# Rotations of later tiles copied from rows transposed as f32 words, without base products

## The chip, the cores and the metric

The kernel runs on all 8 cores of one Trainium2 chip, each with its own eighth of the batch and no exchange between them. The metric is the device time in microseconds (us) of the slowest core, as a median over runs.

## What is computed

A recommendation model. Each of 2048 samples gathers 39 embedding rows of 16 floats (e: 39 x 16), goes through two CIN layers, and then through a three-layer MLP. Cut to what matters:

```
e = stack([tbl_f[ids[:, f]] for f in range(39)], axis=1)      # (2048, 39, 16)
def cin(h, h0, W, b):
    z = einsum('bhd,bmd->bhmd', h, h0)                        # all pairs of rows, per d
    return relu(einsum('oc,bcd->bod', W, z) + b)
y0 = cin(e, e, W0, b0)            # 39*39 pairs -> 128 rows
nxt, direct0 = y0[:, :64], y0[:, 64:]
direct1 = cin(nxt, e, W1, b1)     # 64*39 pairs -> 128 rows
z = sum(concat([direct0, direct1], axis=1), axis=-1)          # over d: 192 features
y = relu(relu([z, dense] @ W_top1 + b_top1) @ W_top2 + b_top2) @ W_top3
```

All data are f32; each core has 256 samples.

## The kernel before

**Tiles and steps.** The 256 samples are cut into 9 tiles: tiles 0 and 1 of 16 samples, tiles 2 to 8 of 32. A tile has 16 x 32 = 512 columns (d, sample); features lie on partitions. The pairs of features are made by multiplying a fixed operand with rotated copies of the features. A buffer `rots` (two of them, used by even and odd tiles) holds 1 + 20 blocks of 128 rows: the "bent" block (three times the 39 features, shifted) and slots 0 to 19, each one the 39 features rotated by some distance and repeated down the partitions. Layer 0 uses the bent block times slots 0 to 6 (117 rows), layer 1 uses y2 (the first 64 rows of layer 0's output, twice) times slots 0 to 19. A step is two slots: VectorE makes z = slots x factor (`pair_products`), TensorE multiplies z with the weights and accumulates in PSUM (`products`, two matmuls for each slot). VectorE may be `NZ` = 8 steps ahead; TensorE runs `LAG` = 2 steps behind in the order of the program. The order is written out by hand: `schedule()` goes through iterations t = 0 to 8, each with tile t's layer 1 (10 steps) and, in between, tile t+1's layer 0 (4 steps). In iterations 0 to 2 and 4 to 7 these are steps 6 to 9 of 14, in iteration 3 they are 8 to 11. "(4, 6)" is step 6 of iteration 4, there the first layer-0 step of tile 5; "step (7,0,0)" is tile 7, layer 0, step 0.

**From rows to slots.** GpSimd gathers each tile's rows with 10 indirect DMAs of 128 rows of 64 bytes (line 379), paced by steps that VectorE has done (`paces`; the first of tile 7 waits for the z of step (3, 12), the first of tile 8 for that of (4, 8)). Partition 32g + b of a tile has sample b's features 10g to 10g+9. `PREPARE` says for each tile after which step each of three things is done: VectorE's `rests` (two subtractions, lines 727 and 731), between which ScalarE rounds to three bf16 parts (line 568); VectorE's `transpose_parts` (line 741, 32 x 32 blocks, bf16), which puts 3 x 10 part rows per group on partitions; and TensorE's `replicate_base` (lines 407 and 408), two bf16 matmuls with 0/1 matrices that add the parts up to the bent block and slot 0 in PSUM. ScalarE's `base_out` copies both into `rots` (line 584, semaphore `base_made`), and `copy_features` writes the 39 features five times over to HBM by two DMAs of 117 and 78 rows on ScalarE's queue (lines 590 and 591). SP waits until both have landed (`copied`) and then reads slots 1 to 19 from there in 7 DMAs (`RUNS`, line 347; six of three slots, 384 rows of 2 KB, and one of slot 19 with 64 rows), each held back until tile t-2 has used those slots. In tiles 0 to 3 some of the slots are made by TensorE in PSUM instead (`in_psum`, line 417).

**ScalarE's order** is fixed too. In iteration t from 4 on it does `prepare(t+2)` (roundings), `base_out(t+2)`, `copy_features(t+2)`, `layer0_out(t+1)`, `layer1_out(t)`; in iterations 2 and 3 `layer0_out(t+1)` comes before `base_out(t+2)`. ScalarE's queue also has five loads at the start (`first`, `selb0`, `fold`, part of `sels`, `selb`), each of 128 rows. SP loads the MLP's weights (11 DMAs, 1.1 MB) behind tile 6's rotations. The MLP for tiles 0 to 5 runs inside iteration 7, that for the rest at the end.

Of the kernel before, what the change touches and what calls it, by code (L numbers as in the profile page):

```python
# [18 lines left out]

STRIDE = 11  # L20
# [23 lines left out]
           4: ((2, 10), (2, 11), (2, 12)), 5: ((3, 8), (3, 9), (3, 11)), 6: ((4, 5), (4, 6), (4, 8))}  # L44
PREPARE.update({k: ((k - 2, 3), (k - 2, 4), (k - 2, 6)) for k in range(7, NT)})
# [95 lines left out]
def dlrm_cin_program(nc, dense_t, ids, first_row, tables, w0_a, w0_b, b0, w1_all, b1, wt1, bt1, wt2, bt2, wt3, bt2_row,  # L141
# [10 lines left out]
    with ctx:  # L152
# [34 lines left out]
        rows = sb("rows", [128, NT, PER_GROUP * D], f32)  # L187
# [105 lines left out]
        def nth(t):  # L293

            return t // 2 + t % 2

        def rots_in(t, j):
            return run_sems[j][t % 2], 16 * sum(by_dma(k, j) for k in range(t % 2, t + 1, 2))
# [25 lines left out]
        def _(sp):  # L324
# [11 lines left out]

            def rotations(t):
                for j, (lo, hi) in enumerate(RUNS):
                    if not by_dma(t, j):
                        continue  # L340
                    if t >= 3:

                        sp.wait_ge(z_made, number[(t - 2, 1, (hi - 1) // 2)] + 1)
                    r = H1 if lo == HALF_SLOT else 128
                    src = bass.AP(tensor=copies.tensor, offset=t * COPIES * F * COLS + first_copy_row(lo) * cols(t),
                                  ap=[[cols(t), r], [6 * cols(t), hi - lo], [1, cols(t)]])
                    sp.dma_start(rot(t, lo, hi)[0:r], src).then_inc(rots_in(t, j)[0], 16)

            for t in range(1, NT):

                sp.wait_ge(copied[t % 2], 2 * 16 * nth(t))
                rotations(t)
                if t == MLP_LOADS:
                    for tile, src in ((dense[:, :], dense_t), (top1a[:, :], wt1[H1:H1 + L1, :]),
                                      (top1b[H1:128, :], wt1[0:H1, :]), (top1b[0:DENSE, :], wt1[H1 + L1:, :]),
                                      (biast1[:, :], bt1), (top2[:, :, :], wt2.rearrange("(k p) n -> p k n", p=128)),
                                      (biast2[:, :], bt2), (top3[:, :], wt3), (bias_row[:, :], bt2_row),
                                      (identity[:, :], unit),
                                      (top3_row[:, :], wt3_row[0:1, :].to_broadcast([last, N2]))):
                        sp.dma_start(tile, src).then_inc(mlp_in, 16)  # L360
# [7 lines left out]
        def _(pool):  # L368
            pace = paces()
            pool.wait_ge(idx_made, 1)  # L370
            for t in range(NT):
                for j in range(GATHERS[t]):
# [6 lines left out]
                    pool.indirect_dma_start(rows[:, t, j * D:(j + 1) * D], None, tables,  # L379
# [4 lines left out]
        def _(pe):  # L384
# [51 lines left out]
            def mlp_first(run):  # L436
                pe.wait_ge(mlp_in, 16 * MLPS)
                pe.wait_ge(dense_made, run + 1)
                if run:

                    pe.wait_ge(feat0_last, 1)
                    pe.wait_ge(base_made, NT)
# [109 lines left out]
        def _(act):  # L552
# [23 lines left out]
            def base_out(t):  # L576
# [4 lines left out]
                if t >= 3:  # L581
                    act.wait_ge(copied[t % 2], 2 * 16 * nth(t - 2))
# [4 lines left out]
            def copy_features(t):  # L587
# [3 lines left out]
                act.dma_start(copy_rows(t, K0, COPIES * F - K0), base[0:COPIES * F - K0, :]).then_inc(copied[t % 2], 16)  # L591

# [79 lines left out]
            for t in range(2, NT):  # L672
                if t + 2 < NT:
                    prepare(t + 2)
# [4 lines left out]
                if 4 <= t < NT - 2:  # L679
                    base_out(t + 2)  # L680
                    copy_features(t + 2)
                if t + 1 < NT:
                    layer0_out(t + 1)
                if t < 4:
                    base_out(t + 2)
                    copy_features(t + 2)
# [8 lines left out]
        def _(dve):  # L695
            waited = set()

            def pair_products(n):
                t, layer, i = order[n]
                w, r, c = len(chunks(layer, i)), 128 if layer else K0, cols(t)  # L700
                if i == 0:
                    if layer:
                        dve.wait_ge(y0_out, 3 * t + 2)
                    else:
# [16 lines left out]

            def rests(t):
                dve.wait_ge(gathered[t], 16 * GATHERS[t])
# [71 lines left out]
            for t in range(NT):  # L795
# [4 lines left out]
                for p in range(len(steps_of(t))):  # L800
# [4 lines left out]
                    for k in prepared_in(t, p, 1):  # L805
                        transpose_parts(k)
                    if t and p == SUM_AT:
                        sum_over_d(t - 1)
# [96 lines left out]
```

## Time and profile before

| | |
|---|---|
| median of 3 runs | 241.57 us (238.53 to 242.65) |
| the profiled execution: own time | 239.7 us |
| its span on the slowest core, core 3 | 237.9 us |
| spans of the eight cores | 231.7 to 237.9 us |
| TensorE / VectorE / ScalarE / GpSimd busy | 220.0 / 160.9 / 45.3 / 92.5 us |
| HBM read / written | 41.20 / 3.00 MB |

The span is from the first to the last instruction of one core; the time has 1.8 us more around it. Busy times are those of the profiled core. PE is TensorE, DVE VectorE, ACT ScalarE, POOL GpSimd, SP SyncE; a q behind a name is the engine's queue that issues DMAs.

### The profile page before, as it was taken

Reading aid. Unit: us, or ns where it says so; the run is one execution under the profiler, and the core shown is the slowest. Engines: PE = TensorE matmul, PEld = TensorE weight load, DVE = VectorE, ACT = ScalarE, POOL = GpSimd, SP = SyncE. Lnnn points to the kernel's source line nnn. Section 1 sums busy time; section 2 is a strip of 40 time slices with the busy share of each in tenths; the row PEclk is TensorE's granted clock in tenths of the full one; section 3 lists DMA queues with packets and bytes.
Section 4 is the critical chain, followed back from the end, with each engine's and each line's share of the span. In section 5 each row is a group of like instructions: output and inputs, shape, how many; then the busy total and the mean of one; then the engine's idle time right before and its main releaser. Section 6 shows DMA issues by size and latency. Waiting matters only on the chain.

```text
span 237.9 us, 1924 instructions; the slowest of 8 cores (231.7 to 237.9 us)
## 1 busy us (share of the span) xinstructions
PE 220.0 (92%) x633; PEld 106.8 (45%) x633; DVE 160.9 (68%) x181; ACT 45.3 (19%) x85; POOL 92.5 (39%) x84
## 2 busy tenths in 40 slices
PE   0395999999599999999999999999999999999996
PEld 0133677745244434443444344434443664434444
DVE  4077566882936996695769999494969874199212
ACT  2024103303400510106104111211121310310011
POOL 2766456564445588866857981000000000000000
PEclk9999799999799999999999999999999999999999
DMA  6645296269986996995699799989937970000000
GB/s 142 155 79 158 45 230 186 70 100 247 271 285 181 258 325 189 303 349 148 157 251 377 199 306 313 335 201 282 378 117 205 371 240 0 0 0 3 0 0 0
DMA packets 27528, 44.33 MB, mean 186 GB/s; under 512 B 4004, under 2 KB 8729, under 8 KB 27518
## 3 DMA queue, kind: packets, MB, share of 16 engines
q1 hardware_dynamic: 22470, 40.18, 54.7%
q0 software_dynamic: 2560, 0.66, 5.5%
q10 hardware_dynamic: 2488, 3.37, 4.2%
q8 instruction: 5, 0.08, 0.2%
q14 instruction: 5, 0.04, 0.1%
HBM read 41.20 MB, written 3.00 MB: 186 GB/s over the span
## 4 chain that ended last, share of the span: by engine, by line
PE 84%; DMA 7%; DVE 3%; issue 3%; ACT 1%; ACTq 1%; DVEq 0%
PE ps L431 74%; DMA rows<-tables,idx 4%; PE ps L417 3%; DMA selb<-sel_bent 3%; PE ps L485 2%; DVE z L719 2%; PE ps L469 1%; PE ps L453 1%; PE ps L502 1%; PE ps L407 1%; PE ps L408 1%; ACTq L653 1%; PE ps L462 0%; ACT rots L584 0%; DVE rots L793 0%
## 5 line engine op out<-in xcount | busy, mean ns | idle before, releaser
L431 PE MATMUL ps<-z,w1s 128*128 128x512 f32 (+3 forms) x360 | 148.1, 559 | 0.0
L379 POOL DMA_INDIRECT rows<-tables,idx x80 | 92.3, 1154 | 50.7 <-DVE z L719 26.6
L719 DVE TENSOR_TENSOR z<-rots,y 128x1024 f32<-128x1024 f32 (+1 forms) x80 | 87.7, 1150 | 20.7 <-ACT y L600 15.4
L431 PEld LDWEIGHTS ps<-z,w1s 128*128 128x128 f32 (+1 forms) x360 | 67.5, 194 | 72.3 <-issue 66.1
L431 PE MATMUL ps<-z,w0s 117*128 117x512 f32 (+1 forms) x126 | 51.6, 546 | 0.0
L431 PEld LDWEIGHTS ps<-z,w0s 117*128 117x128 f32 x126 | 23.1, 190 | 22.5 <-issue 19.7
L719 DVE TENSOR_TENSOR z<-rots 117x1024 f32<-117x1024 f32 (+1 forms) x20 | 20.9, 1084 | 12.0 <-issue 6.8
L600 ACT ACTIVATE y<-ps,bias 64x512 f32<-64x512 f32 (+1 forms) x18 | 11.4, 634 | 56.6 <-PE ps L431 55.9
L719 DVE TENSOR_TENSOR z<-ps,rots 117x512 f32<-117x512 f32 (+2 forms) x16 | 13.6, 858 | 10.6 <-PE ps L417 9.1
L485 PE MATMUL ps<-top1b 128*128 128x512 bf16 x13 | 5.2, 569 | 10.0 <-DMA selb<-sel_bent 10.0
L760 DVE TENSOR_REDUCE feats<-relus 128x64 f32<-128x1024 f32 (+1 forms) x8 | 13.5, 1687 | 0.0
L584 ACT ACTIVATE rots<-ps 128x1024 f32<-128x1024 f32 (+2 forms) x9 | 8.2, 906 | 27.9 <-PE ps L408 25.5
L417 PE MATMUL ps<-ep,sels 128*128 128x256 bf16 (+1 forms) x48 | 11.5, 317 | 1.4 <-DVE z L719 1.2
L612 ACT ACTIVATE relus<-ps,bias 128x512 f32<-128x512 f32 (+1 forms) x9 | 5.8, 640 | 33.2 <-PE ps L431 33.2
L727 DVE TENSOR_TENSOR rest<-rows 128x160 f32<-128x160 f32 (+1 forms) x9 | 3.7, 412 | 11.8 <-DMA rows<-tables,idx 11.7
L568 ACT ACTIVATE parts<-rows 128x160 bf16<-128x160 bf16 x9 | 4.3, 477 | 30.4 <-DMA rows<-tables,idx 30.4
L719 DVE TENSOR_TENSOR z<-ps,y 128x512 f32<-128x512 f32 x10 | 6.7, 688 | 4.3 <-PE ps L417 2.0
L568 ACT ACTIVATE parts<-rest 128x160 bf16<-128x160 bf16 (+1 forms) x18 | 5.7, 335 | 17.5 <-DVE rest L727 17.3
L771 DVE TENSOR_REDUCE feats<-relus 64x32 f32<-64x512 f32 (+1 forms) x2 | 2.0, 1011 | 9.5 <-ACT relus L612 9.5
L417 PEld LDWEIGHTS ps<-ep,sels 128*128 128x128 bf16 x48 | 4.5, 102 | 8.1 <-issue 4.6
L407 PE MATMUL ps<-ep,selb 128*128 128x512 bf16 (+1 forms) x8 | 2.9, 367 | 4.6 <-DVE ep L741 2.6
L485 PEld LDWEIGHTS ps<-top1b 128*128 128x128 bf16 x13 | 1.6, 129 | 12.4 <-issue 12.2
(52 smaller groups left out, 54.8 us busy)
## 6 DMA issues: line engine op xcount, KB each, us to landing
rots<-copies SPq DMA_DIRECT2D x42, 768.0 KB
rots<-copies SPq DMA_DIRECT2D x6, 384.0 KB
copies<-rots ACTq DMA_DIRECT2D x7, 234.0 KB
rows<-tables,idx POOLq DMA_INDIRECT x80
copies<-rots ACTq DMA_DIRECT2D x7, 156.0 KB
w1s<-w_all SPq DMA_DIRECT2D x1, 896.0 KB
rots<-copies SPq DMA_DIRECT2D x7, 128.0 KB
top<-wt SPq DMA_DIRECT2D x1, 512.0 KB
```

Source lines behind the costliest of these rows:

```text
L379: pool.indirect_dma_start(rows[:, t, j * D:(j + 1) * D], None, tables, bass.IndirectOffsetOnAxis(ap=idx[:, at:at + 1], axis=0))\
L407: nc.tensor.matmul(to[:, 0, 0:cols(t)], selb[:, :], ep_of(t), start=True, stop=True)
L417: last = nc.tensor.matmul(to[:, c, 0:cols(t)], sels[:, s, :], ep_of(t), start=True, stop=True)
L431: last = nc.tensor.matmul(acc(layer, t)[:, 0:cols(t)], weights, z[0:r, n % NZ, c, 0:cols(t)], start=first_step and c == 0, stop=final and ...
L485: nc.tensor.matmul(acc(0, 0), blanks[:, 0:128], blanks[:, 0:512], start=True, stop=True)
L568: made = nc.scalar.activation(to, src, ACT.Copy)
L584: nc.scalar.activation(rots[t % 2][:, 0:n, 0:cols(t)], base_bank(t)[:, 0:n, 0:cols(t)], ACT.Copy)\
L600: nc.scalar.activation(y2[half, t % 2, 0:w], acc(0, t)[0:H1, 0:w], ACT.Relu, bias=bias0[0:H1, :])\
L612: nc.scalar.activation(relus[:, t % 2, 0, 0:cols(t)], acc(1, t)[:, 0:cols(t)], ACT.Relu, bias=bias1[:, :])\
L719: nc.vector.tensor_tensor(z[0:r, n % NZ, 0:w, 0:c], operand, factor.unsqueeze(1).to_broadcast([r, w, c]), ALU.mult).then_inc(z_made, 1)
L727: nc.vector.tensor_tensor(rest(t, 1), rows_by_d(t), upper(t, 0), ALU.subtract).then_inc(rest1_made, 1)
L760: nc.vector.tensor_reduce(feats[:, :, STARTS[t]:STARTS[t + 1]], relus[:, t % 2, :, 0:cols(t)].rearrange("p l (d b) -> p l b d", d=D), mybi ...
```

## The change

Tiles 0 to 4 stay as they are. For tiles 5 to 8 (`DIRECT` = 5) the gathers go into a wider buffer (`wide_rows`, 32 feature places per partition, of which 10 are gathered and the others set to zero once, in iteration 1). VectorE transposes it as f32 words in one instruction (`turn`), so that group g's features stand on partitions 32g to 32g+9 of `turned`. There are no bf16 parts, no roundings and no base products. ScalarE's queue writes the features five times over to HBM by four DMAs, one per group, each with 10 (the last 9) feature rows as the outer and the five copies as the second dimension (`copy_turned`). SP reads slot 0 and the bent block from there too, ahead of the first run. The transpose of a tile is placed at step 9 of iteration 3 (tile 5), step 6 of iteration 4 (tile 6) and step 4 of iterations 5 and 6. New waits: the transpose of tile t waits until the copies of tile t-1 have landed; the first gather of tiles 7 and 8 waits for the transpose of tiles 5 and 6; the first layer-0 step waits for slot 0 and the bent block with the first run.

```diff
--- before.py
+++ after.py
@@ -17,6 +17,7 @@
 GATHERS = [PER_GROUP * w // BT for w in WIDTHS]
 GATHER_AT = [sum(GATHERS[:t]) for t in range(NT + 1)]
 
+DIRECT = 5
 STRIDE = 11
 THIRDS = 3
 K0 = THIRDS * F
@@ -41,8 +42,8 @@
 
 
 PREPARE = {1: ((0, -1), (0, -1), (0, 1)), 2: ((1, 1), (1, 2), (1, 4)), 3: ((2, 0), (2, 1), (2, 2)),
-           4: ((2, 10), (2, 11), (2, 12)), 5: ((3, 8), (3, 9), (3, 11)), 6: ((4, 5), (4, 6), (4, 8))}
-PREPARE.update({k: ((k - 2, 3), (k - 2, 4), (k - 2, 6)) for k in range(7, NT)})
+           4: ((2, 10), (2, 11), (2, 12)), 5: ((3, 9), None, None), 6: ((4, 6), None, None)}
+PREPARE.update({k: ((k - 2, 4), None, None) for k in range(7, NT)})
 
 
 AT_ONCE = GATHER_AT[2]
@@ -184,7 +185,9 @@
         ids_in = sb("ids_in", [128, GATHER_AT[NT]], i32)
         first = sb("first", [128, GATHER_AT[NT]], i32)
         idx = sb("idx", [128, GATHER_AT[NT]], i32)
-        rows = sb("rows", [128, NT, PER_GROUP * D], f32)
+        rows = sb("rows", [128, DIRECT, PER_GROUP * D], f32)
+        wide_rows = sb("wide_rows", [128, 2, 32 * D], f32)
+        turned = sb("turned", [128, COLS], f32)
         rest1 = sb("rest1", [128, D, PER_GROUP], f32)
         rest2 = sb("rest2", [128, D, PER_GROUP], f32)
         parts = sb("parts", [128, 2, D, 32], bf16)
@@ -290,12 +293,15 @@
         def bent_of(t):
             return rots[t % 2][:, 0, 0:cols(t)]
 
-        def nth(t):
-            return t // 2 + t % 2
+        def copies_out(t):
+            return 16 * sum(GROUPS if k >= DIRECT else 2 for k in range(1, t + 1) if k % 2 == t % 2)
 
         def rots_in(t, j):
-            return run_sems[j][t % 2], 16 * sum(by_dma(k, j) for k in range(t % 2, t + 1, 2))
+            return run_sems[j][t % 2], 16 * sum(by_dma(k, j) + 2 * (j == 0 and k >= DIRECT) for k in range(t % 2, t + 1, 2))
+        def row_of(t, j):
+            return (wide_rows[:, t % 2, j * D:(j + 1) * D] if t >= DIRECT else rows[:, t, j * D:(j + 1) * D])
 
         def rows_by_d(t):
             return rows[:, t, 0:GATHERS[t] * D].rearrange("p (j d) -> p d j", d=D)
@@ -334,6 +340,8 @@
             sp.wait_ge(gathered[1], 16 * GATHERS[1])
             sp.dma_start(w1s[:, FIRST_WEIGHTS:C1, :], w1_all[:, FIRST_WEIGHTS:C1, :]).then_inc(w1_in, 16)
 
+            bent_row = F - STRIDE * (THIRDS - 1)
             def rotations(t):
                 for j, (lo, hi) in enumerate(RUNS):
                     if not by_dma(t, j):
@@ -342,13 +350,18 @@
 
                         sp.wait_ge(z_made, number[(t - 2, 1, (hi - 1) // 2)] + 1)
                     r = H1 if lo == HALF_SLOT else 128
+                    if t >= DIRECT and j == 0:
+                        sp.dma_start(rot(t, 0, 1), copy_rows(t, first_copy_row(0), 128)).then_inc(rots_in(t, j)[0], 16)
+                        src = bass.AP(tensor=copies.tensor, offset=t * COPIES * F * COLS + bent_row * cols(t),
+                                      ap=[[STRIDE * cols(t), THIRDS], [cols(t), F], [1, cols(t)]])
+                        sp.dma_start(bent_of(t)[0:K0, :], src).then_inc(rots_in(t, j)[0], 16)
                     src = bass.AP(tensor=copies.tensor, offset=t * COPIES * F * COLS + first_copy_row(lo) * cols(t),
                                   ap=[[cols(t), r], [6 * cols(t), hi - lo], [1, cols(t)]])
                     sp.dma_start(rot(t, lo, hi)[0:r], src).then_inc(rots_in(t, j)[0], 16)
 
             for t in range(1, NT):
 
-                sp.wait_ge(copied[t % 2], 2 * 16 * nth(t))
+                sp.wait_ge(copied[t % 2], copies_out(t))
                 rotations(t)
                 if t == MLP_LOADS:
                     for tile, src in ((dense[:, :], dense_t), (top1a[:, :], wt1[H1:H1 + L1, :]),
@@ -376,7 +389,10 @@
                         pool.wait_ge(w_done, k + 1)
                     elif k >= S0:
                         pool.wait_ge(z_made, pace[k - S0] + 1)
-                    pool.indirect_dma_start(rows[:, t, j * D:(j + 1) * D], None, tables,
+                    if j == 0 and t >= DIRECT + 2:
+                        pool.wait_ge(ep_made, t - 1)
+                    pool.indirect_dma_start(row_of(t, j), None, tables,
                                             bass.IndirectOffsetOnAxis(ap=idx[:, at:at + 1], axis=0))\
                         .then_inc(gathered[t], 16)
 
@@ -439,7 +455,7 @@
                 if run:
 
                     pe.wait_ge(feat0_last, 1)
-                    pe.wait_ge(base_made, NT)
+                    pe.wait_ge(base_made, DIRECT)
                     pe.wait_ge(s_made, run)
                     for m in range(N1 // 128):
                         first_of(run, m)
@@ -579,7 +595,7 @@
 
                     act.wait_ge(z_made, number[(t - 2, 1, 0)] + 1)
                 if t >= 3:
-                    act.wait_ge(copied[t % 2], 2 * 16 * nth(t - 2))
+                    act.wait_ge(copied[t % 2], copies_out(t - 2))
                 n = 2 if t else 1
                 nc.scalar.activation(rots[t % 2][:, 0:n, 0:cols(t)], base_bank(t)[:, 0:n, 0:cols(t)], ACT.Copy)\
                     .then_inc(base_made, 1)
@@ -589,6 +605,15 @@
                 act.wait_ge(base_made, t + 1)
                 act.dma_start(copy_rows(t, 0, K0), base[0:K0, :]).then_inc(copied[t % 2], 16)
                 act.dma_start(copy_rows(t, K0, COPIES * F - K0), base[0:COPIES * F - K0, :]).then_inc(copied[t % 2], 16)
+            def copy_turned(t):
+                act.wait_ge(ep_made, t + 1)
+                for g in range(GROUPS):
+                    lo, hi = PER_GROUP * g, min(PER_GROUP * (g + 1), F)
+                    src = turned[32 * g:32 * g + hi - lo, :].unsqueeze(1).to_broadcast([hi - lo, COPIES, COLS])
+                    to = bass.AP(tensor=copies.tensor, offset=(t * COPIES * F + lo) * COLS,
+                                 ap=[[COLS, hi - lo], [F * COLS, COPIES], [1, COLS]])
+                    act.dma_start(to, src).then_inc(copied[t % 2], 16)
 
             def layer0_out(t):
                 act.wait_ge(w_done, number[(t, 0, S0 - 1)] + 1)
@@ -670,18 +695,17 @@
             base_out(3)
             copy_features(3)
             for t in range(2, NT):
-                if t + 2 < NT:
+                if t + 2 < DIRECT:
                     prepare(t + 2)
                 if t == MLP_T:
                     dense_in(0)
                     mlp_out(0)
                     mlp_out(1)
-                if 4 <= t < NT - 2:
-                    base_out(t + 2)
-                    copy_features(t + 2)
+                if DIRECT <= t + 2 < NT:
+                    copy_turned(t + 2)
                 if t + 1 < NT:
                     layer0_out(t + 1)
-                if t < 4:
+                if t + 2 < DIRECT:
                     base_out(t + 2)
                     copy_features(t + 2)
                 if t == MLP_T:
@@ -701,7 +725,7 @@
                 if i == 0:
                     if layer:
                         dve.wait_ge(y0_out, 3 * t + 2)
-                    else:
+                    elif t < DIRECT:
                         dve.wait_ge(base_made, t + 1)
                 if n in psum_rank:
                     dve.wait_ge(rep_done, psum_rank[n] + 1)
@@ -719,7 +743,18 @@
                 nc.vector.tensor_tensor(z[0:r, n % NZ, 0:w, 0:c], operand,
                                         factor.unsqueeze(1).to_broadcast([r, w, c]), ALU.mult).then_inc(z_made, 1)
 
+            def turn(t):
+                dve.wait_ge(gathered[t], 16 * GATHERS[t])
+                if t > DIRECT:
+                    dve.wait_ge(copied[(t - 1) % 2], copies_out(t - 1))
+                nc.vector.transpose(turned[:, :], wide_rows[:, t % 2, :].rearrange("p (j d) -> p d j", d=D))\
+                    .then_inc(ep_made, 1)
             def rests(t):
+                if t >= DIRECT:
+                    turn(t)
+                    return
                 dve.wait_ge(gathered[t], 16 * GATHERS[t])
                 if t:
 
@@ -804,6 +839,8 @@
                         rests(k)
                     for k in prepared_in(t, p, 1):
                         transpose_parts(k)
+                    if t == 1 and p in (10, 11):
+                        nc.vector.memset(wide_rows[:, p % 2, PER_GROUP * D:32 * D], 0.0)
                     if t and p == SUM_AT:
                         sum_over_d(t - 1)
                     if t == NT - 1 and p == 3:
```

## Rows read from the trace of the kernel before

**Rows 1.** The page: its head, and busy time, share and instructions of each engine.

```profile
span 237.9 us, 1924 instructions; the slowest of 8 cores (231.7 to 237.9 us)
PE 220.0 (92%) x633; PEld 106.8 (45%) x633; DVE 160.9 (68%) x181; ACT 45.3 (19%) x85; POOL 92.5 (39%) x84
```

**Rows 2.** The chain that ended last, in order of time: start us, us, what.

```profile
49.23 10.09 DMA rows<-tables,idx
...
62.65 6.84 PE ps L431 x12
...
82.60 22.71 PE ps L431 x52
...
168.91 0.22 PE ps L407
169.12 0.22 PE ps L408
```

**Rows 3.** Groups of instructions, shapes apart: count, busy us, mean ns, idle before.

```profile
L584 ACT ACTIVATE rots<-ps 128x1024 f32<-128x1024 f32 x7 | 7.2, 1025 | 25.5 <-PE ps L408 25.5
...
L741 DVE STREAM_TRANSPOSE ep<-parts 128x512 bf16<-128x512 bf16 x7 | 4.9, 705 | 0.7 <-ACT parts L568 0.7
...
L568 ACT ACTIVATE parts<-rows 128x160 bf16<-128x160 bf16 x9 | 4.3, 477 | 30.4 <-DMA rows<-tables,idx 30.4
...
L727 DVE TENSOR_TENSOR rest<-rows 128x160 f32<-128x160 f32 x7 | 3.1, 444 | 3.4 <-DMA rows<-tables,idx 3.4
```

**Rows 4.** Timeline of VectorE: start us, us, instructions, idle before them in brackets.

```profile
100.23 0.70 DVE L741 STREAM_TRANSPOSE ep<-parts 128x512 bf16<-128x512 bf16 x1
...
121.01 1.22 DVE L719 TENSOR_TENSOR z<-rots 117x1024 f32<-117x1024 f32 x1 [3.62 <-DMA rots<-copies]
...
143.04 1.83 DVE L719 TENSOR_TENSOR z<-rots 117x1024 f32<-117x1024 f32 x2 [0.50 <-DMA rots<-copies]
...
165.89 4.10 DVE L719 TENSOR_TENSOR z<-rots 117x1024 f32<-117x1024 f32 x4 [2.38 <-issue]
...
185.34 3.49 DVE L719 TENSOR_TENSOR z<-rots 117x1024 f32<-117x1024 f32 x3
```

**Rows 5.** Timeline of ScalarE and its DMA queue.

```profile
108.36 1.39 ACT L600 ACTIVATE y<-ps,bias 64x512 f32<-64x512 f32 x2 [8.81 <-PE ps L431]
...
111.53 0.31 ACTq L590 DMA_DIRECT2D copies<-rots  x1
...
126.20 0.47 ACTq L591 DMA_DIRECT2D copies<-rots  x1
```

**Rows 6.** Timeline of SP's DMA queue, stretches of 2 us.

```profile
114.64 1.42 SPq L347 DMA_DIRECT2D rots<-copies  x3
134.07 2.91 SPq L347 DMA_DIRECT2D rots<-copies  x4
154.56 3.23 SPq L347 DMA_DIRECT2D rots<-copies  x3
177.56 0.90 SPq L347 DMA_DIRECT2D rots<-copies  x2
```

**Rows 7.** Windows: busy us of each engine, PEclk, DMA share, GB/s.

```profile
174.00:180.00 6.00, 6.00 (x16) 2.65 (x15) 3.84 (x5) 2.05 (x3) 0.00 (x0) 1.00 0.14 50
180.00:186.00 6.00, 6.00 (x15) 2.33 (x14) 6.00 (x6) 0.91 (x2) 0.00 (x0) 1.00 0.96 282
186.00:192.00 6.00, 6.00 (x27) 3.85 (x26) 4.87 (x5) 1.25 (x4) 0.00 (x0) 1.00 1.05 397
```

**Rows 8.** DMA queues of the page: packets, MB, share of 16 engines.

```profile
q1 hardware_dynamic: 22470, 40.18, 54.7%
q0 software_dynamic: 2560, 0.66, 5.5%
q10 hardware_dynamic: 2488, 3.37, 4.2%
```

## The prediction

> **What bounds the kernel now.** I read the span and the busy shares first. The eight cores take 231.7 to 237.9 us and the profiled one is the slowest; its TensorE is busy for 92% of it [rows 1]. A share is only an average, so the next view is the chain of waits in order of time. Up to 62 us it also passes through VectorE and a gather of feature rows (10.09 us, for tile 3). From 62.65 us to the last layer it is TensorE alone: products (line 431), the small MLP, and one pair of lines 407 and 408 per tile [rows 2]. What the reader is to see there: time saved on VectorE, ScalarE or a transfer after 62 us is worth nothing in itself, and time lost there costs nothing until VectorE's lead over TensorE is used up.
>
> How large that lead is can be read from VectorE's timeline. It waited for rotated copies at tile 5's first layer-0 step (until 121.01, 3.62 us), at tile 6's third (143.04, 0.50 us) and before tile 7's first (165.89, 2.38 us, which the profile names issue; the reads of tile 7 had been under way since 154.56) [rows 4, 6]. Through all of it the chain has TensorE without a gap. At 165.89 VectorE begins step (7,0,0). TensorE reaches lines 407/408 for tile 8 at 168.91 [rows 2], which the program puts right behind the product of two steps before (7,0,0). So the lead there was 3 to 4 steps, at 1.75 us a step (four products; 52 took 22.71 us [rows 2]) some 5 us.
>
> **The change part by part.**
>
> *Base products gone (tiles 5 to 8).* The pair stands in the chain at 0.22 + 0.22 us [rows 2], and the same view has 0.43 or 0.44 us for each of the other three tiles. Four tiles give 1.74 us, all on the path. What is late next is the following product, which is waiting already. This is the whole of the forecast's gain.
>
> *VectorE.* Per tile it loses two subtractions (the first 0.444 us) and a bf16 transpose of 0.705 us [rows 3]. It gains a transpose of 128x512 f32 words with a strided source, which the trace does not show. Bounds: 0.705 us (the same number of elements) and 1.22 us (the 128x1024 f32 product, twice the elements [rows 4]). I take 0.8, near the same operation. VectorE gets lighter, off the path: nothing. The two memsets of 352 columns at tile 1's steps 10 and 11 cost less than the 512-element transpose each, 0 to 0.7 us, and behind them the chain waits for tile 3's gather until 59.32 [rows 2]: nothing, at worst 1.4 us if that cover were gone.
>
> *ScalarE.* Three roundings (the first 0.477 us) and a copy out of PSUM of 1.025 us go [rows 3]; two DMA issues (0.31 us the first [rows 5]) become four. The issuing now waits for the transpose, and layer0_out(t+1) is queued behind it. For tile 5 the transpose comes at about 101 us, where the old one was (100.23 [rows 4]), and layer0_out(4) runs at 108.36 [rows 5]. From tile 6 on, layer0_out(t+1) needs products of at least three steps behind the transposing one, plus TensorE's lag: 5 to 10 us, for 2 us of issuing. Nothing.
>
> *Added waits.* The transpose of tile t waits for the copies of tile t-1, with all VectorE products queued behind it. The copies of tile 6, issued near 120 and landed 3 to 8 us later (3.1 for tile 5, 7.9 for tile 6 [rows 5, 6]), are there by 128; tile 7's transpose stands eleven steps behind tile 6's at about 138. GpSimd's first gather of tile 7 waits for the transpose of tile 5, of step (3,9), but its pace already holds it for step (3,12); tile 8's waits for step (4,6)'s and is held for (4,8). Nothing.
>
> *Transfers start earlier.* Tile 5's copies are issued at 102 instead of 111.53 [rows 5]: no rounding, no product, no place behind layer0_out(4). They meet tile 4's reads, so I give them 7 us to land (like tile 6's 7.9), and tile 5's reads start at 109 instead of 114.64 [rows 6]. In the same way tile 6's start at about 128 instead of 134.07; tile 7's at 148 to 150 instead of 154.56, as the MLP loads ahead of them on SP move up too; tile 8's at 169 instead of 177.56 [rows 6]. That is a gain of 5 to 8 us for each tile's first read.
>
> *Transfers grow.* Slot 0 (128 rows of 2 KB) and the bent slot (117) add 0.49 MB to the 4.7 MB read per tile. Queue 1 moved 40.18 MB in 54.7% of the span of 16 engines [rows 8]: 19.3 GB/s for each engine, or 106 ns for 2 KB. Single stretches at a share near 1 give 87 ns (397 GB/s at 1.05) to 111 ns (282 GB/s at 0.96) [rows 7]. Spread evenly, the additions are 15 rows per engine, 1.6 us of a period of 23.6 us, and between tile 7 and tile 8 the engines now stand almost still for 6 us (share 0.14 [rows 7]).
>
> But they are not spread evenly. Queue 10 has 2488 packets [rows 8]. Its data are five constant loads of 128 rows and eight pairs of copies of 117 + 78 rows, 2200 in all. The 288 left are one for each share that a DMA is split into if the five loads have 16 shares and the sixteen copies 13 (80 + 208); with 16 throughout it would be 336. So the shares go by the rows: 13 divides 117 and 78. The bent copy reads 3 blocks of 39 rows, and 3 is then the only common split: three engines carry 39 rows each. The new writes split in 10, 10, 10 and 9.
>
> The Trainium skill says this on the page DMA: Bandwidth & Descriptors, section Why a DMA increments its semaphore by 16 and not by 1: a DMA issued by SP or ACT uses as many engines, up to 16, as divide the slowest dimension of both its access patterns. The trace agrees, by the 288 packets; an even split would make the additions 1.6 us per engine, this rule about 5 on three of them.
>
> Per tile the three engines take the 148 rows of before, 8 of slot 0, 39 of the bent slot and up to 20 of the writes (15 before): 215 against 163. At 106 ns that is 22.8 us, and with the gathers (queue 0 has 5.5% of the span for the 80 gathers [rows 8], 1.6 us for ten) 24.4 us against a period of 23.2. They lag 1.2 us a tile, 5 us over four tiles, less than the earlier start and VectorE's lead together. A tile's first step needs slot 0, the bent slot and the first run, 71 rows or 7.5 us where 24 rows took 2.5: the earlier start is given back there, no more. By this ledger tile 6's first step can start at 139, tile 7's at 164 (before 165.89 [rows 4]), tile 8's at 186 (before 185.34 [rows 4], without a wait). No stall of TensorE: nothing, bounded above by rival A and below by nothing, as TensorE has no wait there to lose.
>
> **Sum.** Against the profiled execution: span 237.9 less 1.74 is 236.2 us; with the 1.8 us around the span (its own time is 239.7) 238.0 us, a ratio of 0.993. The three runs of before have a median of 241.57 (238.53 to 242.65), 1.9 us above the profiled one; I apply the ratio to the median: 239.8 us.
>
> **The rivals.**
>
> A. *The three engines with the bent copy set the pace* (slower). Place: the first layer-0 step of tiles 5 to 8. It decides from the time of a row: 215 rows and 1.6 us fill the period of 23.2 us at 100 ns; at 111 ns the lag is 2.3 us a tile. For it: VectorE waits 0.5 to 3.6 us for these copies already now [rows 4]. If writes on ten engines land so late behind queued reads that the earlier start is eaten too, four tiles lose 9 us, VectorE's lead covers some 2, and 7 us stand on top of 239.8: 247 us. Should the bent copy go to a single engine, its 117 rows are 12 us in each tile, and it would be over 260. Against it: when the other engines are idle, the three need not share the memory with them, and 87 ns was reached with all at work. Chance 0.12.
>
> B. *The gain is eaten in part or whole.* The same mechanism short of the point: one or two waits of TensorE at first steps of tiles 5 to 7, 1 to 4 us together, 242 us. For it speaks the ledger's 1 or 2 us of room at tiles 6 and 7. Chance 0.22.
>
> C. *A larger gain.* The stretch up to 62 us, with its gather of 10.09 us [rows 2], varies between cores and runs, and no part of the change acts there. So this needs waits of TensorE behind late reads in the timed runs, which the profiled one does not have and the earlier start removes: 2.5 us of them plus 1.74, and a little luck, 235.5 us. Chance 0.06.
>
> The forecast itself, TensorE without a gap and 1.74 us shorter, has 0.60.
>
> **How the numbers follow.** 239.8 is the forecast's time. Its own spread is that of the runs before, 2 to 3 us either way; the range takes in B and the nearer part of A: 236.8 to 244.5. A measurement of this kernel can't tell less than about 2% from no change, 236.7 to 246.4 us: faster by more 0.06 (C), slower by more 0.12 (A), the rest 0.82.
>
> **What would show it.** In the changed profile the base products of tiles 5 to 8 are gone from a chain that is TensorE's alone from about 62 us on. Queue 10 has 2540 packets (720 for the constants, 4 x 221 for tiles 1 to 4, 4 x 234 for 5 to 8) and queue 1 has 1056 more (245 rows and 19 shares, four times). The f32 transpose takes 0.7 to 1.2 us, and tile 5's reads start near 109 us. Rival A would show as idle TensorE around (5,0,0) to (8,0,0), released by a VectorE product that waited for copies, and perhaps as a lower granted clock behind it. The prediction is wrong if TensorE idles over 1 us in all after 62 us, or if the stretch before 62 us moves.

## The result

The change made the kernel slower: a median of 242.71 us in 10 runs (240.64 to 276.04), against 239.25 us for the kernel before (10 runs, 238.01 to 242.65). The ratio is 1.0132, with a 95% interval of 1.0081 to 1.0184: clear of no change, though under the 2% that the prediction held to be tellable. All ratios here are of fast runs alone; in slow ones, such as that of 276.04 us, the cores of a half of the chip show a lower granted clock.

The prediction had 239.8 us, a ratio of 0.993. It gave a chance of 0.22 to one or two short waits of TensorE, and 0.12 to the rival that made the kernel slower by over 2%. It started from a median of 3 runs, 2.3 us above that of ten, so the ratio is the fair measure: 1.0132 over 0.993, a miss of 2.0%.

The page of the kernel after: head, busy times of the engines, and the DMA queues (packets, MB, share of 16 engines) [rows 1, 8].

```profile
span 241.8 us, 1883 instructions; the slowest of 8 cores (232.1 to 241.8 us)
PE 218.9 (91%) x625; PEld 105.8 (44%) x625; DVE 160.0 (66%) x175; ACT 37.4 (15%) x69; POOL 91.6 (38%) x84
...
q1 hardware_dynamic: 23526, 42.19, 60.0%
...
q10 hardware_dynamic: 2540, 3.37, 4.0%
```

The packets are the forecast's to the last one, 1056 more on queue 1 and 2540 on queue 10: the bent copy is in 3 shares, the writes are in 10, 10, 10 and 9. But queue 1's share rose by a tenth (54.7 to 60.0%) for 5% more bytes.

The chain that ended last, core 7: start us, us, what. It answers [rows 2], where it was TensorE alone from 62.65 us.

```profile
77.86 19.29 PE ps L447 x44
97.15 1.21 DVE z L743
98.36 0.97 DVE turned L751
...
100.80 7.28 DMA copies<-turned
...
108.10 0.33 SPq L354
...
109.37 10.67 DMA rots<-copies
...
120.06 0.04 DVE z L743
...
121.21 1.05 DVE turned L751
...
123.74 8.27 DMA copies<-turned
...
132.03 0.34 SPq L354
...
133.22 10.85 DMA rots<-copies
...
144.09 1.24 DVE z L743
...
151.57 2.97 SPq L373
...
156.56 0.35 SPq L354
...
157.76 13.88 DMA rots<-copies
...
171.66 1.24 DVE z L743
...
173.03 16.92 PE ps L447 x34
```

What the reader is to see: between 97 and 173 us the chain has left TensorE. It goes round a loop, once for each tile: write (7.28 and 8.27 us), first reads (10.67, 10.85 and 13.88 us), the first product on VectorE, the transpose queued behind that product (120.06 to 121.21), the next write. For tile 7 it goes through SP's issuing of the MLP loads (line 373, to 156.5). TensorE is still busy for most of this time, from VectorE's lead; but the loop is now slower than TensorE, uses that lead up, and then sets the pace.

VectorE's timeline on the same core [rows 4] has the waits, in brackets, and the transpose that the forecast bounded at 0.7 to 1.2 us and put at 0.8:

```profile
98.28 1.04 DVE L751 STREAM_TRANSPOSE turned<-wide_rows 128x512 f32<-128x512 f32 x1
...
120.06 1.23 DVE L743 TENSOR_TENSOR z<-rots 117x1024 f32<-117x1024 f32 x1 [6.56 <-DMA rots<-copies]
...
144.09 2.36 DVE L743 TENSOR_TENSOR z<-rots 117x1024 f32<-117x1024 f32 x2 [4.90 <-DMA rots<-copies]
...
171.66 2.36 DVE L743 TENSOR_TENSOR z<-rots 117x1024 f32<-117x1024 f32 x2 [8.25 <-DMA rots<-copies]
```

Who waited behind 62 us, on core 7 (us in total, times, longest), and three windows (busy us of PE, PEld, DVE, ACT, POOL, then PEclk, DMA share, GB/s) [rows 7]:

```profile
DVE z L743 <- DMA rots<-copies: 26.3, 9, 8.2
PE ps L447 <- DVE z L743: 6.2, 4, 2.5
```

```profile
120.00:126.00 6.00, 4.57 (x7) 1.96 (x8) 5.94 (x6) 0.00 (x0) 3.05 (x3) 0.72 0.99 310
...
168.00:174.00 6.00, 3.48 (x8) 1.40 (x7) 2.34 (x2) 0.00 (x0) 0.00 (x0) 0.95 1.05 327
174.00:180.00 6.00, 6.00 (x12) 2.39 (x11) 5.59 (x6) 0.00 (x0) 0.00 (x0) 0.76 1.01 320
```

TensorE's timeline has the two long gaps, at tiles 5 and 7; the other two, 0.24 and 1.26 us, are at tile 4's steps (97.38 and 102.30), ahead of tile 5's reads:

```profile
121.44 2.96 PE L447 MATMUL ps<-z,w0s 117*128 117x512 f32 x4 [2.16 <-DVE z L743]
...
173.03 5.37 PE L447 MATMUL ps<-z,w0s 117*128 117x512 f32 x8 [2.52 <-DVE z L743]
```

TensorE idled 6.2 us, and behind the two long gaps the mean granted clock was 0.72 and 0.76 in stretches of 6 us, that is for part of them 1.2 instead of 2.4 GHz. An estimate of the cost is 0.28 x 6 + 0.05 x 6 + 0.24 x 6 = 3.4 us more, at most, as TensorE idled for a part of the first two. Such a fall doesn't follow every gap: a longer one in a kernel below, core 1 of the one with 39 outermost, was followed by the full clock.

```profile
124.01 1.95 PE L438 MATMUL ps<-z,w0s 117*128 117x512 f32 x4 [2.94 <-DVE z L726]
```

```profile
120.00:126.00 6.00, 3.06 (x8) 1.06 (x7) 3.31 (x4) 0.00 (x0) 1.21 (x3) 1.00 1.03 315
126.00:132.00 6.00, 6.00 (x16) 2.69 (x15) 6.00 (x6) 2.27 (x3) 4.87 (x4) 1.00 1.05 384
```

**A stretch that no early event disturbs.** The cores differ by what happened before 62 us, so I take from each core the time from tile 4's base product (line 407, after 423) to the first matmul of the MLP (453, after 469). TensorE's timelines: the undisturbed stretch of before (core 4), that of the kernel below with all three changes (core 1), and that of the kernel after (core 7).

```profile
76.05 0.38 PE L407 MATMUL ps<-ep,selb 128*128 128x512 bf16 x1
...
179.75 0.43 PE L453 MATMUL ps<-feats,top1b 128*128 128x160 f32 x2
```

```profile
76.22 0.38 PE L423 MATMUL ps<-ep,selb 128*128 128x512 bf16 x1
...
178.19 0.43 PE L469 MATMUL ps<-feats,top1b 128*128 128x160 f32 x2
```

```profile
77.27 0.38 PE L423 MATMUL ps<-ep,selb 128*128 128x512 bf16 x1
...
189.79 0.43 PE L469 MATMUL ps<-feats,top1b 128*128 128x160 f32 x2
```

103.70, 101.97 and 112.52 us. Read the same way, the eight cores of before have 103.7 (three times within 0.01), 103.88, 104.31, 105.16, 105.43 and 106.81 us; after they have 103.99 to 112.52, no core at the floor (the shortest stretch that any core shows). 103.70 less 101.97 is 1.73 us, the forecast's 1.74: four pairs of base products. What was lost against the floor is 2.0 to 10.6 us on the cores of after, and 0 to 3.1 us already on those of before. The time ahead of the stretch did not move: it starts at 75.59 to 82.00 us before and at 75.94 to 80.66 after.

### The profile page after: what moved, and what is told of

Same layout as the page of the kernel before. It is cut to its first block, busy times and chain, and to the rows that moved or that the text cites. A ratio compares the mean times of both kernels' runs of the same rounds, so it can differ in the third digit from the quotient of the medians.

```text
span 241.8 us, 1883 instructions; the slowest of 8 cores (232.1 to 241.8 us)
## 1 busy us (share of the span) xinstructions
PE 218.9 (91%) x625; PEld 105.8 (44%) x625; DVE 160.0 (66%) x175; ACT 37.4 (15%) x69; POOL 91.6 (38%) x84
## 3 DMA queue, kind: packets, MB, share of 16 engines
q10 hardware_dynamic: 2540, 3.37, 4.0%
## 4 chain that ended last, share of the span: by engine, by line
PE 59%; DMA 25%; SPq 6%; DVE 5%; ACTq 2%; issue 2%; ACT 0%; DVEq 0%
PE ps L447 50%; DMA rots<-copies 15%; DMA copies<-turned 6%; SPq L373 4%; DMA selb<-sel_bent 4%; DVE z L743 3%; PE ps L433 3%; PE ps L501 2%; ACTq L616 1%; SPq L357 1%; PE ps L485 1%; PE ps L469 1%; DVE turned L751 1%; PE ps L518 1%; ACTq L678 1%
## 5 line engine op out<-in xcount | busy, mean ns | idle before, releaser
L447 PE MATMUL ps<-z,w1s 128*128 128x512 f32 (+3 forms) x360 | 144.7, 549 | 0.0
L447 PEld LDWEIGHTS ps<-z,w1s 128*128 128x128 f32 (+1 forms) x360 | 66.2, 190 | 71.5 <-issue 65.3
L447 PE MATMUL ps<-z,w0s 117*128 117x512 f32 (+1 forms) x126 | 55.1, 578 | 6.2 <-DVE z L743 6.2
L395 POOL DMA_INDIRECT wide_rows<-tables,idx x40 | 50.4, 1261 | 25.5 <-DVE z L743 17.9
L395 POOL DMA_INDIRECT rows<-tables,idx x40 | 41.0, 1024 | 25.1 <-DVE z L743 12.5
L447 PEld LDWEIGHTS ps<-z,w0s 117*128 117x128 f32 x126 | 24.0, 198 | 32.6 <-issue 28.2
L762 DVE TENSOR_TENSOR rest<-rows 128x160 f32<-128x160 f32 (+1 forms) x5 | 2.0, 390 | 10.9 <-DMA rows<-tables,idx 10.9
L584 ACT ACTIVATE parts<-rows 128x160 bf16<-128x160 bf16 x5 | 2.4, 487 | 22.8 <-DMA rows<-tables,idx 22.8
L630 ACT ACTIVATE relus<-ps,bias 64x512 f32<-64x512 f32 (+1 forms) x9 | 5.7, 635 | 0.2
L600 ACT ACTIVATE rots<-ps 128x1024 f32<-128x1024 f32 (+2 forms) x5 | 4.1, 811 | 6.9 <-PE ps L424 3.8
```

Of the source, the lines that this page charges most:

```text
L395: pool.indirect_dma_start(row_of(t, j), None, tables, bass.IndirectOffsetOnAxis(ap=idx[:, at:at + 1], axis=0))\
L447: last = nc.tensor.matmul(acc(layer, t)[:, 0:cols(t)], weights, z[0:r, n % NZ, c, 0:cols(t)], start=first_step and c == 0, stop=final and ...
L600: nc.scalar.activation(rots[t % 2][:, 0:n, 0:cols(t)], base_bank(t)[:, 0:n, 0:cols(t)], ACT.Copy)\
L630: nc.scalar.activation(relus[H1:128, t % 2, 1, 0:w], acc(0, t)[H1:128, 0:w], ACT.Relu, bias=bias0[H1:128, :]).then_inc(y0_out, 1)
```

## The experiments

Theories: **three engines** (the one bent DMA, 39 rows on each of three engines, holds the first reads), **bytes** (0.49 MB more per tile on a full memory, however spread), **MLP loads** (SP's issues ahead of tile 7), **transpose behind a waiting product**. Ratios are to the kernel before on the same chip, with 95% intervals; "under the changed kernel" compares two such ratios. In the code `...` stands for what is left out, and most increments of semaphores are left out too.

### The bent block in three DMAs

```diff
-                        src = bass.AP(... ap=[[STRIDE * cols(t), THIRDS], [cols(t), F], [1, cols(t)]])
-                        sp.dma_start(bent_of(t)[0:K0, :], src)
+                        for third in range(THIRDS):
+                            sp.dma_start(bent_of(t)[third * F:(third + 1) * F, :],
+                                         copy_rows(t, bent_row + third * STRIDE, F))
```

> The bent block of tiles 5 to 8 is read by three DMAs of 39 rows instead of one of 3 x 39; the bytes and rows are the same, but 39 splits into 13 shares. Theory 'three engines' (the one bent DMA puts 39 rows on each of three engines and these hold the first read of a tile back): the first layer-0 step of tiles 5 to 7 starts 7 to 9 us after SP's first read instead of 11 to 14, TensorE's idle time behind 62 us falls under 1 us, and the time is 238 to 240 us, 0.993 to 1.003 of before. Theory 'bytes' (0.49 MB more for each tile on a memory that is full is what makes reads late, wherever they are spread): no change, 242 to 243 us, with the first step still 11 us or more behind. Queue 1 has 144 packets more (13 x 3 shares for 3, four times).

Measured: 238.44 us, ratio 0.9976 [0.9935, 1.0017], 1.5% under the changed kernel. The first reads in its chain (core 1, tiles 5, 6 and 7):

```profile
109.92 6.78 DMA rots<-copies
...
132.05 6.88 DMA rots<-copies
...
155.26 12.12 DMA rots<-copies
```

Against 10.67, 10.85 and 13.88. "Three engines" stands for tiles 5 and 6. Tile 7's is hardly better, which that theory did not expect, and TensorE still waited 2.4 us there where under 1 us was expected.

### The bent read left out

```diff
-                        sp.dma_start(bent_of(t)[0:K0, :], src).then_inc(rots_in(t, j)[0], 16)
```

> The bent read of tiles 5 to 8 is left out, with its 0.24 MB per tile (the layer-0 products of these tiles then use the bent block of an earlier tile, so the output is another). It bounds what that read costs. 'Three engines' and 'bytes' both expect it to be faster than the changed kernel: 238 to 239 us. What tells them apart is its distance to the kernel with the same read in three DMAs: within 0.5 us by 'three engines', 2 us or more by 'bytes'.

Measured: 236.54 us, ratio 0.987 [0.9794, 0.9947]. That is 1.1% under the kernel with three DMAs, where "three engines" expected 0.2% and "bytes" 0.8% or more. So both count: the form of the read about 1.5%, its rows about 1%; but the intervals overlap, and the second figure is the weaker.

### The disputed read by itself, in the kernel before

Three forms of reading 117 rows of 2 KB ahead of the first run of tiles 5 to 8 into a buffer that nobody uses. The first step of each of these tiles waits for this read too, so that only its landing counts; the rest of the kernel before stays.

```diff
+                    if t >= 5 and j == 0:
+                        src = bass.AP(... ap=[[STRIDE * cols(t), THIRDS], [cols(t), F], [1, cols(t)]])
+                        sp.dma_start(unused[0:K0, t - 5, :], src)          # 3 blocks of 39
```
```diff
+                        for third in range(THIRDS):                        # three DMAs of 39
+                            sp.dma_start(unused[third * F:(third + 1) * F, t - 5, :], copy_rows(...))
```
```diff
+                        src = bass.AP(... ap=[[THIRDS * cols(t), F], [cols(t), THIRDS], [1, cols(t)]])
+                        sp.dma_start(unused[0:F, t % 2, :, :], src)        # one DMA, 39 outermost
```

> The kernel before, unchanged but for one more DMA on SP ahead of the first run of tiles 5 to 8: the bent read of the changed kernel (3 blocks of 39 rows) into a buffer that nobody uses, with the first layer-0 step waiting for it. The disputed cost by itself. 'Three engines': the first layer-0 step of these tiles starts 3 to 5 us later behind SP's first read than before, and the time is 240.5 to 242 us, 1.005 to 1.012 of before. 'Bytes': the time is that of the kernel with the same rows in three DMAs.

> The kernel before with the same 117 rows for tiles 5 to 8 read by three DMAs of 39 rows (13 shares each) into the unused buffer. 'Three engines': 0.998 to 1.003 of before and at least 0.4% under the kernel with the single DMA. 'Bytes': within 0.2% of that kernel.

> The kernel before with one more DMA of 117 rows for tiles 5 to 8, as in the run with the read of 3 blocks, again one DMA with a three-dimensional source, but with 39 as the slowest dimension of both sides (39 partitions, three rows each): 13 shares. It tells the number of shares from the number of DMAs and from the shape of the pattern. 'Three engines': 1.001 to 1.008 of before, like three DMAs of 39 rows (1.0041). If a single DMA or its three-dimensional pattern was what cost time: near 1.025.

Measured: 1.025 [1.0223, 1.0278]; 1.0041 [1.0002, 1.008]; 1.0065 [1.0028, 1.0102]. Their queue 1, in this order:

```profile
q1 hardware_dynamic: 22950, 41.14, 57.1%
```

```profile
q1 hardware_dynamic: 23094, 41.14, 59.3%
```

```profile
q1 hardware_dynamic: 22678, 41.14, 55.9%
```

Over the 22470 of before these are 4 x (117 + 3), 4 x (117 + 39) and 4 x (39 + 13) packets: 3 shares, 3 x 13 and 13 (the last reads three rows as one packet of 6 KB). The same bytes in one DMA cost 2.5% in three shares and 0.65% in thirteen. "A single DMA or its three-dimensional pattern" is out, and so is "bytes" as the main cause. Two expected sizes were missed: 1.005 to 1.012 for the first, 1.025 measured, and narrowly 0.998 to 1.003 for the second, 1.0041 measured. On core 2 the first step of tile 5 starts 9.7 us behind SP's first read (line 350) in the kernel with three shares, and 6.5 us with three DMAs (line 348):

```profile
109.26 0.85 SPq L350 DMA_DIRECT2D unused<-copies  x1
```

```profile
118.95 1.23 DVE L725 TENSOR_TENSOR z<-rots 117x1024 f32<-117x1024 f32 x1 [6.85 <-DMA rots<-copies]
```

```profile
109.32 1.16 SPq L348 DMA_DIRECT2D unused<-copies  x3
```

```profile
115.80 1.23 DVE L725 TENSOR_TENSOR z<-rots 117x1024 f32<-117x1024 f32 x1 [3.66 <-DMA rots<-copies]
```

It is so on every core: 9.6 to 11.0 us with three shares, 6.5 to 7.9 with three DMAs, 5.8 to 8.1 with 39 outermost, and 5.0 to 7.1 in the kernel before. That 39 rows lay on each of three engines is read from the number of shares; no row names the engines.

### The writes in ten shares, in the kernel before

```diff
-                act.dma_start(copy_rows(t, 0, K0), base[0:K0, :])
-                act.dma_start(copy_rows(t, K0, COPIES * F - K0), base[0:COPIES * F - K0, :])
+                for lo in range(0, F, PER_GROUP):                  # tiles 5 to 8
+                    hi = min(lo + PER_GROUP, F)
+                    src = base[lo:hi, :].unsqueeze(1).to_broadcast([hi - lo, COPIES, COLS])
+                    act.dma_start(bass.AP(... ap=[[COLS, hi - lo], [F * COLS, COPIES], [1, COLS]]), src)
```

> The kernel before, but the copies of tiles 5 to 8 are written as in the changed kernel: four DMAs of 10, 10, 10 and 9 feature rows times five copies instead of two of 117 and 78 rows, from the same place and at the same time. It prices the write's new form by itself: ten engines take 20 rows each where thirteen took 15. By the count of rows that is 5 rows of 0.1 us and two more issues for each tile, in front of reads that have 2 to 3 us of lead behind them: 1.000 to 1.005 of before.

Measured: 242.51 us, ratio 1.0122 [1.0064, 1.018]. A miss: I had 1.000 to 1.005. The four issues take 1.87 to 2.26 us on ScalarE's queue in the kernel after, where two took some 0.8 [rows 5], 1.0 for tile 7:

```profile
99.35 2.03 ACTq L616 DMA_DIRECT2D copies<-turned  x4
122.28 2.26 ACTq L616 DMA_DIRECT2D copies<-turned  x4
```

How much of the 1.2% is the later last issue, how much the 20 rows per engine instead of 15, and how much the reading of ten partitions five times over, was not separated. Nor was it tested what this form costs in the changed kernel, where it stays in all variants.

### Where the MLP loads stand

```diff
-MLP_LOADS = 6
+MLP_LOADS = 5        # or 7
```

> The eleven MLP loads on SP go behind tile 5's rotations instead of tile 6's. Theory 'MLP loads' (what costs time is tile 7's first read, queued on SP behind 11 us of loads): tile 7's reads start some 8 us earlier, its wait is gone, tile 6's reads (copies land at 132) are hardly later, and the time falls by 2 to 3 us to 240 us. Theory 'three engines': tile 7's wait moves to tile 6 or shrinks, the one at tile 5 stays; 241.5 us or more.

> The changed kernel with its eleven MLP loads on SP behind tile 7's rotations instead of tile 6's (they are needed only 20 us later). Theory 'MLP loads' (the 11 us of issuing on SP hold back tile 7's first read): that read starts at 147 to 149 instead of 156.6, the 6 to 8 us wait before tile 7's first step is gone, and the time falls to 241 us, with the waits at tiles 5 and 6 left. If nothing of it is true, 242.7.

> The kernel before with its MLP loads behind tile 7's rotations. It separates the gain of the change from that of the moved loads. If TensorE loses next to nothing behind 62 us in the kernel before, the loads hold nothing up there: 0.998 to 1.001 of before. If its short waits at the first steps of tiles 5 to 7 on some cores count (0.3 to 2.1 us of idle time on three of eight cores), 0.994 to 0.997.

Measured: behind tile 5, 244.34 us, 1.0174 [1.0069, 1.028], where "MLP loads" expected 240 us. There was no gain. Tile 7's wait went (0.52 us, core 1), but tile 6's took its place, 14.6 us behind SP's first read at 134.32:

```profile
148.89 2.36 DVE L743 TENSOR_TENSOR z<-rots 117x1024 f32<-117x1024 f32 x2 [9.40 <-DMA rots<-copies]
```

Behind tile 7, 240.05 us, 1.0035 [1.0004, 1.0066], 1.0% under the changed kernel. In the kernel before the same move gains nothing, 1.0032 [0.9994, 1.0069]. With the loads behind tile 7, SP's first read of tile 7 and VectorE's first product of it, on the slowest core (3):

```profile
147.99 0.33 SPq L354 DMA_DIRECT2D rots<-copies  x1
```

```profile
164.07 4.10 DVE L743 TENSOR_TENSOR z<-rots 117x1024 f32<-117x1024 f32 x4 [1.11 <-DMA rots<-copies]
```

The read starts at 147.99 instead of 156.56 on the slowest core of the changed kernel (66.6 instead of 79.3 us behind tile 4's base product), and the wait is 1.11 instead of 8.25 us. "MLP loads" holds for tile 7.

### The transposes earlier, and all together

```diff
-           4: ..., 5: ((3, 9), None, None), 6: ((4, 6), None, None)}
+           4: ..., 5: ((3, 7), None, None), 6: ((4, 5), None, None)}
```

> The f32 transposes of tiles 5 and 6 stand two steps and one step earlier: at step 7 of iteration 3, ahead of tile 4's first layer-0 product, and at step 5 of iteration 4, ahead of tile 5's. Theory 'transpose behind a waiting product' (tile 6's copies start late since its transpose is queued behind the product that waits for tile 5's reads, and so each late tile makes the next late): tile 6's copies are issued near 113 instead of 122, its reads start 5 us earlier, TensorE's idle time halves, 240 to 241 us. Theory 'three engines': the copies start earlier but meet reads still running on the loaded engines; 242 us.

> The changed kernel with the bent block in three DMAs, the transposes of tiles 5 and 6 earlier, and the MLP loads behind tile 7's rotations. If the three effects are separate and TensorE then waits nowhere behind 62 us, only the 1.74 us of base products are left as the difference to before: 0.993 of it, 237.5 us. By 'bytes' some waits of VectorE for copies stay, and the ratio is 0.997 or more, no better than with the three DMAs alone (0.9976).

> The changed kernel with the bent block in three DMAs and the MLP loads behind tile 7's rotations, but the transposes where the change put them. If the place of the transposes still counts once the reads are fast, it is slower than with the earlier transposes (0.9879 of before) by 0.3% or more; if VectorE's lead then covers it, equal to that within 0.3%.

Measured: the transposes alone 240.85 us, 0.9993 [0.9943, 1.0042], 1.4% under the changed kernel. Tile 6's copies are issued at 114.50 and its reads start at 124.56 us (core 3), but TensorE's idle time did not halve as expected: its profile has 5.2 us against 6.2. All three changes: 236.52 us, 0.9879 [0.9844, 0.9913]; three DMAs and the moved loads without the earlier transposes 235.56 us, 0.9864 [0.9832, 0.9896]. Once the reads are quick and tile 7 is not behind the loads, the place of the transposes no longer counts: VectorE's lead covers it. The gains of the other two add up: 1.5 and 1.0% alone, 2.6% together. The last, best kernel beats before by 1.4% and the changed one by 2.6%. It gains more than the 0.7% of the base products. Over the stretch from tile 4's base product to the MLP, its cores have 101.96 to 103.45 us, those of before 103.70 to 106.81: the floor is 1.74 us lower and the longest stretch 1.6 us nearer to it. That this is the rest of the gain fits, but isn't shown: in the profiled execution of before the slowest core is core 3, with 103.88 us, late since before the stretch.

## Why the prediction was wrong, step by step

- **Base products, 1.74 us on the path**: right. The floors are 103.70 and 101.97 us. **Shares of 13, 10 and 3**: right, by the packets of both queues. **The memsets and GpSimd's waits: nothing**: right, none of them is in the chain. **VectorE's and ScalarE's edits: nothing**: this held only as long as TensorE set the pace. The f32 transpose takes 1.04 us, within the bounds but 0.24 over the 0.8 taken, and it stands in the chain with the four issues, the last of which starts 1.4 us behind the first.
- **"Transfers start earlier", 5 to 8 us for each tile**: the step that failed. The forecast was made for core 3 of the kernel before, where the stretch starts at 82.00 us; on core 7 of the kernel after it starts at 77.27. That tile 5's reads start at 108.10 there, near the forecast's 109, is therefore no hit. Counted from the start of the stretch, in us, medians of the eight cores with the forecast from core 3:

| | SP's first read: before | forecast | after | first step behind it: before | after |
|---|---|---|---|---|---|
| tile 5 | 32.9 | 27 | 29.3 | 6.1 | 10.6 |
| tile 6 | 52.5 | 46 | 52.0 | 6.1 | 10.9 |
| tile 7 | 73.5 | 66 to 68 | 75.8 | 8.6 | 14.4 |
| tile 8 | 96.1 | 87 | 91.4 | 7.7 | 18.8 |

  Tile 5 gained 3.6 us, tile 6 next to nothing, tile 8 4.7 us, and tile 7's reads came later than before. Tile 6's transpose stands in the program behind tile 5's first product, which waits for tile 5's reads. The old transpose stood there too (122.15 below), but with a shorter wait ahead of it: it came 40.2 us into the stretch, the new one on core 7 (121.21) 43.9. I had moved the MLP loads up with tile 6's reads; they were issued up to 156.5, as SP's queue stood behind the slower reads of tile 6, and tile 7's reads at 156.56 stood behind them. The runs with each of the two places changed (1.4% and 1.0% quicker) bear both out.

```profile
82.00 0.38 PE L407 MATMUL ps<-ep,selb 128*128 128x512 bf16 x1
```

```profile
122.15 0.70 DVE L741 STREAM_TRANSPOSE ep<-parts 128x512 bf16<-128x512 bf16 x1
```

- **"Transfers grow": 5 us later first steps, given back by the earlier start.** The 5 us were right for tiles 5 to 7 (4.5, 4.8 and 5.8 us by the table) and too low for tile 8 (11.1). The ledger's 7.5 us where 24 rows took 2.5 were both too low. The giving back was not, as the start above was missing. The same read in the kernel before, which has no earlier start, costs 2.5%. Whether the three engines fall back by 1.2 us a tile, as the ledger has it, no row tells.
- **"TensorE has no wait there to lose"**: read from one core. Core 3 was the slowest since its stretch began late, and behind that it lost only 0.2 us. On core 6 of the same execution the stretch is 3.1 us over the floor, on three others 0.6 to 1.7 us, and TensorE waited for VectorE four times:

```profile
PE ps L431 <- DVE z L719: 2.1, 4, 0.7
```

  In the kernel after it waited on all eight cores, 1.5 to 6.2 us behind 62 us.
- **The writes on ten engines**: counted as up to 5 rows; by themselves they cost 1.2% in the kernel before.
- **A gap can cost more than its length**: rival A's price had no clock in it. On the slowest core up to 3.4 us of the 10.6 lost are lower clock behind two gaps, by the estimate above.

What happened is the picture of rivals A and B, waits of TensorE at first steps (here of tiles 5 and 7) behind the copies held up by three engines. Its price, 1.3%, lies between the two: B's 242 us is 1.002 of the 241.57 it started from, A's 247 us 1.022. The forecast gave them 0.34 together and the case without any wait 0.60. The measured time, 242.71 us, lies inside 236.8 to 244.5, but on the other side of before than the forecast's, and that it lies inside is luck: as a ratio the range ends at 1.012, and it is the starting median, 2.3 us too high, that takes 242.71 in.

By the rule that the forecast cited from the Trainium skill, page DMA: Bandwidth & Descriptors, section Why a DMA increments its semaphore by 16 and not by 1, three engines would carry the bent copy; the trace agrees (480 packets more for four such DMAs in the kernel before, 4 x 120). The forecast priced this nearly right at the first step and was wrong in what would pay for it.

## What to carry to other kernels

Count the shares of every DMA whose landing something waits for: a pattern whose slowest dimension is small (3 blocks) splits it into as few shares. Reordering the dimensions or cutting it into several DMAs is a small edit: here the same read then cost 0.65 or 0.4% instead of 2.5%. Before counting on an earlier start, follow the next round of the loop: what the new instruction is queued behind on its engine, and what is queued on the same DMA issuer ahead of the transfer. Slack read from the profiled core is not the slack of the other seven, and a time read on one core is set beside another core's only from a point that both share; compare an undisturbed stretch on all cores before pricing a loss at nothing.

## What the runs showed of the hardware

Unexpected in size: 117 rows of 2 KB, four times, in three shares cost the kernel before 2.5% (6 us), in thirteen 0.4 to 0.65%. Queue 1 took 57.1% of 16 engines for 41.14 MB with the former and 59.3% with the three DMAs, so the share of all engines does not show the slower form. Unexpected too: writing the same 195 rows with four DMAs in ten shares instead of two in thirteen cost 1.2%. After TensorE had idled for 2.16 and 2.52 us, its mean granted clock was 0.72 and 0.76 over 6 us (1.2 GHz for part of them), yet it stayed at 1.00 behind a gap of 2.94 us in another kernel.
